# A fused attention and expert kernel: S4D set-up and vector work spread over three engines, exponentials by sequence, planner times set group by group

### What does this kernel compute?

```python
x = x + tanh(g_xattn[0]) * xattn(layernorm(x), ctx_768, ...)
x = x + tanh(g_ffn[0]) * ffn(layernorm(x), ...)

def xattn(x_text, x_vision, ...):
    scores = einsum('bthd,bghd->bhtg', Q, K) / sqrt(DH)      # 4 heads of 32, 77 keys
    topv, topi = top_k(scores, 32)
    attn = zeros_like(scores).at[bi, hi, ti, topi].set(softmax(topv))
    c_t = einsum('btg,bgd->btd', attn.mean(axis=1), x_vision @ Wv)
    x = layernorm(x_text) * (1 + mod_gate * scale_in) + mod_gate * shift_in   # FiLM from c_t
    y = s4d(x, ...)                  # K = 2 Re sum dC * exp(dtA * t), convolution by FFT
    y = y * (1 + mod_gate * scale_out) + mod_gate * shift_out
    xt = x_text + y
    xt = xt + gelu(layernorm(xt) @ W1 + b1) @ W2 + b2
    return layernorm(xt)

def ffn(x, ...):                     # 4 MLP experts (128-512-128, gelu), 4 KAN experts
    rw, sel = top_k(softmax(x @ gate_W), 2)
    # KAN: layernorm, 8 values 1 - tanh((h - grid) / 2) ** 2 each, matmul; twice
    return einsum('eth,te->th', expert_out, w_full)
```

### What does the change do?

It moves work between engines, cuts some steps in smaller ones, and gives the planner a table of times.

- From VectorE to GpSimd: `early`; nine products and sums of `s4_half`; the coarse half of `s4_pow` (four operations on 128x1024); two scalings of constants; the weights of the combination (new step `wts`).
- From VectorE to ScalarE: the 32 angle operations of `s4_args` (new step `s4_angle`, ahead of `s4_exp`); the copies of `k`; the normalising of `ln1_out` and `ln3_out` (as scale and bias, for which GpSimd makes minus mean times scale).
- Softmax: `probs_a` on GpSimd is gone. After round 0 of a sequence VectorE makes the negated, scaled maximum of its 4 heads; `probs_b` takes the exponential of one sequence, in 4 activations with that as bias, in place of one activation for 4 sequences. `probs_c` and `attn_sum` go in two halves.
- `ln1` and `ln4` give their first scale early; the second is made in steps `ln1_again` and `ln4_again`. The sum of `xnew` and `bout` moves ahead of `ln3_out` (`x2`).
- `kan_const` is cut in quarters on TensorE, layer 1 with due time KC1. The four `scores` of a group are due close together.
- `combine` of every second group goes to ScalarE (8 scalings) and GpSimd (2 sums).
- BEGIN and DUE set each group's times.

The core of the diff:

```diff
-AHEAD = 26.0
+GB = "XA"
+SCSTEP = 0.01
+BEGIN = [20.8, 62.4, 135.6, 151.5, 197.1, 269.4, 277.4, 386.3]
+DUE = [83.3, 164.1, 176.2, 235.2, 290.8, 371.8, 515.5, 576.7]
+KC1 = 110.0
...
-        part(dve, ("scores", g, b), 0.45, at(x), (pe, ("scores", g, b)), (pool, ("mask", g)), *old(pool, "attn_sum"))
+        part(dve, ("scores", g, b), 0.45, at(0.10 + SCSTEP * b), (pe, ("scores", g, b)), (pool, ("mask", g)), *old(pool, "attn_sum", 1))
         for r in range(4):
-            part(dve, ("topk", g, b, r), 1.68, at(x + 0.02 + 0.02 * r), (dve, ("topk", g, b, r - 1) if r else ("scores", g, b)))
-    part(dve, ("probs_a", g), 0.1, at(0.47), *[(dve, ("topk", g, b, 0)) for b in range(G)])
-    part(pool, ("probs_a", g), 2.3, at(0.47), (dve, ("probs_a", g)))
-    part(act, ("probs_b", g), 3.5, at(0.49), (pool, ("probs_a", g)))
-    part(dve, ("probs_c", g), 3.7, at(0.50), (act, ("probs_b", g)), *[(dve, ("topk", g, b, 3)) for b in range(G)])
-    part(pool, ("probs_c", g), 2.35, at(0.53), (dve, ("probs_c", g)))
-    part(pool, ("attn_sum", g), 2.6, at(0.54), (pool, ("probs_c", g)), *old(pe, "attn_turn"))
-    part(pe, ("attn_turn", g), 0.7, at(0.56), (pool, ("attn_sum", g)), *old(pe, "film", 3), bank="XB", reader=(act, ("attn_turn", g)))
+            part(dve, ("topk", g, b, r), 1.85 if r == 0 else 1.68, at(x + 0.02 + 0.02 * r), (dve, ("topk", g, b, r - 1) if r else ("scores", g, b)),
+                 *([(dve, ("topk", g, b - 1, 0))] if b and r == 0 else []))
+        part(act, ("probs_b", g, b), 1.5, at(x + 0.04), (dve, ("topk", g, b, 0)), *([(act, ("probs_b", g, b - 1))] if b else []))
+    for h in range(2):
+        x = 0.30 + 0.18 * h
+        part(dve, ("probs_c", g, h), 2.1, at(x), (act, ("probs_b", g, 2 * h + 1)), (dve, ("topk", g, 2 * h, 3)), (dve, ("topk", g, 2 * h + 1, 3)),
+             *([(dve, ("probs_c", g, 0))] if h else []))
+        part(pool, ("probs_c", g, h), 1.25, at(x + 0.02), (dve, ("probs_c", g, h)), *old(pe, "attn_turn"))
+        part(pool, ("attn_sum", g, h), 1.6, at(x + 0.03), (pool, ("probs_c", g, h)), *([(pool, ("attn_sum", g, 0))] if h else []))
+    part(pe, ("attn_turn", g), 0.7, at(0.54), (pool, ("attn_sum", g, 1)), *old(pe, "film", 3), bank="XB", reader=(act, ("attn_turn", g)))
...
-    part(dve, ("s4_args",), 12.5, 40.0, (act, ("s4_turn",)))
-    part(act, ("s4_args",), 5.0, 41.0, (dve, ("s4_args",)), (act, ("s4_exp",)))
-    part(dve, ("s4_pow",), 10.2, 42.0, (act, ("s4_args",)), (pe, ("b1",)), (act, ("wvf",)))
-    part(pe, ("s4_taps",), 8.3, 43.0, (dve, ("s4_pow",)))
+    part(act, ("s4_exp",), 6.2, 40.0, (act, ("s4_turn",)), (act, ("wvf",)), (act, ("s4_angle", 1)))
+    for i in range(2):
+        part(act, ("s4_angle", i), 4.2, 36.0 + i, (act, ("s4_turn",)), *([(act, ("s4_angle", 0))] if i else []))
+        part(dve, ("s4_args", i), 3.6, 37.0 + i, (act, ("s4_angle", i)))
+        part(act, ("s4_sin", i), 2.5, 41.0 + i, (dve, ("s4_args", i)), (act, ("s4_exp",)))
+    part(dve, ("s4_pow",), 2.4, 42.0, (act, ("s4_sin", 0)))
+    part(pool, ("s4_pow",), 9.8, 42.0, (act, ("s4_sin", 1)))
+    part(pool, ("consts",), 1.2, 44.0, (pe, ("b1",)), (act, ("wvf",)))
+    part(dve, ("consts",), 2.4, 44.0, (pe, ("b1",)), (act, ("wvf",)))
+    part(pe, ("s4_taps",), 8.3, 43.0, (dve, ("s4_pow",)), (pool, ("s4_pow",)))
...
-        part(pe, ("kan_const", e, 1), 4.2, 80.0 + 2.0 * e, (act, ("s4_taps",)), (pe, ("kan_const", e - 1, 1) if e else ("kan_const", 3, 0)))
+        for q in range(4):
+            part(pe, ("kan_const", e, 0, q), 1.05, 60.0 + 2.0 * e, (sp, ("late_loads", 5), 12.0),
+                 *([(pe, ("kan_const", e, 0, q - 1))] if q else [(pe, ("kan_const", e - 1, 0, 3))] if e else []),
+                 **(dict(bank=("XB", "XC")[e // 2], reader=(act, ("kan_const", e | 1, 0))) if e % 2 == 0 and q == 0 else {}))
+            part(pe, ("kan_const", e, 1, q), 1.05, KC1 + 2.0 * e, (act, ("s4_taps",)), (sp, ("late_loads", 5), 12.0),
+                 *([(pe, ("kan_const", e, 1, q - 1))] if q else [(pe, ("kan_const", e - 1, 1, 3) if e else ("kan_const", 3, 0, 3))]))
...
+        for g in range(FIRST_GROUP[c], FIRST_GROUP[c] + CHUNK_GROUPS[c]):
+            begin, due = BEGIN[g], DUE[g]
+            attention(plan, g, lambda x: begin + x * (due - begin))
...
+            def s4_angle(i):
+                act.wait_ge(stack_sb, 1)
+                if i == 0:
+                    for b in range(NB):
+                        t = act.activation(pw_r[:, b, :], stk[:, 1, :], ACT.Identity, bias=misc[:, 0:1], scale=float(b))
+                else:
+                    for k in range(NA):
+                        act.activation(pw_cs[:, 0, k, :], stk[:, 1, :], ACT.Identity, bias=quarter[:, :], scale=float(NB * k))
+                        t = act.activation(pw_cs[:, 1, k, :], stk[:, 1, :], ACT.Identity, scale=float(NB * k))
+                t.then_inc(pow_angle, 1)
...
+            def probs_b(g, b):
+                act.wait_ge(guard_ready, G * g + b + 1)
+                for h in range(H):
+                    t = act.activation(scr[:, b, h, :], scr[:, b, h, :], ACT.Exp, bias=sm16[:, 0, H * b + h:H * b + h + 1], scale=SCALE)
+                t.then_inc(exp_ready, 1)
+
+            def normalise(dst, src, i):
+                for b in range(G):
+                    t = act.activation(dst[:, b, :], src[:, b, :], ACT.Identity, bias=sml[:, 4 * i + 3, b:b + 1],
+                                       scale=sml[:, 4 * i + 1, b:b + 1])
...
+            def ln_scale(g, i, shift):
...
+                t, r, v, nb = (sml[:, 4 * i + k, :] for k in range(4))
+                if shift:
+                    if g >= 1:
+                        pool.wait_ge((x0_ready, None, n_ready)[i], g)
+                    pool.tensor_scalar(nb, mv[:, i, :, 0], -1.0, None, ALU.mult)
+                link(pool.tensor_scalar(t, mv[:, i, :, 1], EPS, None, ALU.add))
+                ins = pool.tensor_tensor(r, t, minus_half[:, :], ALU.pow)
+                if shift:
+                    link(ins)
+                    ins = pool.tensor_tensor(nb, nb, r, ALU.mult)
+                ins.then_inc(scale_ready[i], 1)
...
+            def s4_pow():
+                pool.wait_ge(pow_sin, 2)
+                pool.wait_ge(pow_exp, 2)
+                link(pool.tensor_tensor(pw_cs[:, 0], pw_cs[:, 0], stk[:, 2:3, :].broadcast_to([P, NA, D]), ALU.mult))
+                link(pool.tensor_tensor(pw_cs[:, 1], pw_cs[:, 1], stk[:, 3:4, :].broadcast_to([P, NA, D]), ALU.mult))
+                link(pool.tensor_tensor(pw_cs[:, 0], pw_cs[:, 0], pw_cs[:, 1], ALU.add))
+                pool.tensor_tensor(pw_a, pw_a, pw_cs[:, 0], ALU.mult).then_inc(coarse_made, 1)
...
+                if r == 0:
+
+                    ts(sm16[:, 0, H * b:H * b + H], top[:, b, :, 0, 0], GUARD, -SCALE, ALU.max, ALU.mult).then_inc(guard_ready, 1)
```

More of the change, by code:

```diff
@@ L915, in s4_spectrum, with kan_const @@
                 pe.matmul(O[:, D:2 * D], dft[:, 1, :], kl, start=True, stop=True).then_inc(kf_ps, 1)
-            def kan_const(e, layer):
-                if e == 0 and layer == 0:
+            def kan_const(e, layer, q):
+                if e == 0 and layer == 0 and q == 0:
                     pe.wait_ge(in_kw, 16 * 3 * NE)
@@ L1337, in h1_turn, with combine @@
                 t.then_inc(h1_sb, 1)
-            run("ACT", dict(cols=cols_, tm=tm, wvf=wvf_, c_turn=c_turn, s4_dt=s4_dt, s4_half=s4_half, s4_turn=s4_turn, s4_exp=s4_exp, s4_args=s4_args, s4_taps=s4_taps,
-                     s4_spectrum=s4_spectrum, kan_const=kan_const, x0_turn=x0_turn, q=q_, probs_b=probs_b, attn_turn=attn_turn,
+            def combine(g):
+                y = y_of[g]
+                act.wait_ge(wts_made, NGROUPS)
+                act.wait_ge(y_in[g], 32)
+                for k in range(2):
+                    for b in range(G):
+                        t = act.activation(y[:, k, b, :], y[:, k, b, :], ACT.Copy, scale=wts[:, G * g + b, k:k + 1])
+                t.then_inc(y_scaled, 1)
+            run("ACT", dict(cols=cols_, tm=tm, wvf=wvf_, c_turn=c_turn, s4_dt=s4_dt, s4_half=s4_half, s4_turn=s4_turn, s4_angle=s4_angle, s4_exp=s4_exp, s4_sin=s4_sin, s4_taps=s4_taps,
+                     s4_spectrum=s4_spectrum, kan_const=kan_const, x0_turn=x0_turn, q=q_, k=k_, probs_b=probs_b, ln1_out=ln1_out, ln3_out=ln3_out, attn_turn=attn_turn,
                      ctx=ctx_, film=film_, ht_turn=ht_turn, xmlp_a=xmlp_a, xf_turn=xf_turn, gate_b=gate_b, regs=regs, k_in=k_in,
                      m_in=m_in,
-                     tanh=tanh, square=square, hid=hid, h1_turn=h1_turn))
+                     tanh=tanh, square=square, hid=hid, h1_turn=h1_turn, combine=combine))
         @block.gpsimd
@@ new lines, in _ @@
+            run("POOL", dict(early=early, s4_half=s4_half, s4_pow=s4_pow, consts=consts,
+                     ln1=lambda g: ln_scale(g, 0, True), ln1_again=lambda g: ln_again(g, 0), ln2=lambda g: ln_scale(g, 1, False),
```

(4 more changed lines are left out.)

405 lines of the change are left out of this document (203 added, 202 removed).

### Where does the old version spend its time?

How to read it: one execution, slowest core, us unless ns; L and a number is a source line. 1 busy time by engine, 2 the same in 40 slices (tenths; PEclk the granted TensorE clock), 3 DMA queues, 4 the chain that set the end, 5 groups by cost and what they waited for, 6 DMA issues and landing times.

```text
span 1135.3 us, 21635 instructions
## 1 busy us (share of the span) xinstructions
PE 915.5 (81%) x5925; PEld 773.5 (68%) x5925; DVE 811.0 (71%) x3524; ACT 629.6 (55%) x1262; POOL 488.2 (43%) x534
## 2 busy tenths in 40 slices
PE   2778524753399998999989898989999989999980
PEld 1466312531179887877888788869888989899870
DVE  6983878948867685889977997798664664535446
ACT  1232111421077966884767586658757768668750
POOL 2023245334454642764574466454663551311330
PEclk9889755866589999999999999999999999999995
DMA  5979002100120220112021201120122211210108
GB/s 175 374 200 287 29 10 55 45 0 24 31 71 20 89 58 21 57 51 76 6 68 42 73 11 57 42 63 20 57 68 85 83 50 46 73 54 16 37 2 222
DMA packets 79361, 80.83 MB, mean 71 GB/s; under 512 B 14726, under 2 KB 57080, under 8 KB 78727
## 3 DMA queue, kind: packets, MB, share of 16 engines
q1 hardware_dynamic: 72270, 68.87, 20.4%
q0 software_dynamic: 6976, 10.57, 2.9%
...
## 4 chain that ended last, share of the span: by engine, by line
PE 46%; DVE 33%; issue 6%; POOL 5%; ACT 5%; DMA 2%; DVEq 1%; ACTq 0%; SPq 0%; POOLq 0%
PE O L1116 14%; PE Z L1112 12%; DVE left L1713 6%; DVE top L1710 4%; PE O L1139 3%; PE XB L1028 2%; ACT ring L1316 2%; DVE ring L1910 2%; PE XB L1021 2%; DMA ybuf<-yk,places 2%; ACT h L1335 2%; PE HA L1128 1%; PE V L1128 1%; PE XC L1021 1%; DVE x L1674 1%
## 5 line engine op out<-in xcount | busy, mean ns | idle before, releaser
L1116 PEld LDWEIGHTS O<-kw,ring 128*128 128x128 f32 x2144 | 261.8, 193 | 43.3 <-issue 39.0
L1116 PE MATMUL O<-kw,ring 128*128 x2144 | 270.9, 278 | 21.9 <-DVE ring L1910 20.1
L1112 PE MATMUL Z<-kw,ring 128*128 x1072 | 256.8, 384 | 1.1 <-issue 1.1
L1112 PEld LDWEIGHTS Z<-kw,ring 128*128 128x128 f32 x1072 | 198.2, 193 | 31.1 <-issue 8.1
L1910 DVE TENSOR_TENSOR ring<-ring 128x512 f32<-128x512 f32 (+1 forms) x239 | 159.1, 714 | 62.7 <-ACT ring L1316 61.5
L1316 ACT ACTIVATE ring<-h,misc 128x512 f32<-128x512 f32 (+1 forms) x272 | 187.4, 710 | 18.6 <-PE Z L1112 13.2
L1316 ACT ACTIVATE ring<-xa,misc 128x512 f32<-128x512 f32 (+1 forms) x136 | 95.2, 709 | 20.5 <-PE O L1116 18.8
L1321 ACT ACTIVATE ring<-ring 128x512 f32<-128x512 f32 (+1 forms) x169 | 104.4, 625 | 3.1
L1498 POOL DMA_INDIRECT ybuf<-ym,places x67 | 79.7, 1189 | 39.5 <-issue 20.6
L1491 POOL DMA_INDIRECT ybuf<-yk,places x67 | 67.0, 1001 | 52.5 <-DVE yk L1939 35.1
L1328 ACT ACTIVATE mg<-HA,cols 128x128 f32<-128x128 f32 x134 | 38.3, 368 | 83.5 <-PE O L1139 55.1
...
## 6 DMA issues: line engine op xcount, KB each, us to landing
mw<-in_L_ffn_mlp_W SPq DMA_DIRECT2D x71, 256.0 KB, 12.0
...
```

The source lines that it names most:

```text
L1112: t = pe.matmul(Z[b // 2][:, (b % 2) * F2:(b % 2 + 1) * F2], basis, kw0f[:, bass.ds(ek[s][b] + k * F2, F2)], start=(k == 0 and b % 2 == 0) ...
L1116: t = pe.matmul(O[:, b * D:(b + 1) * D], basis, kw1f[:, bass.ds(el[s][b] + k * D, D)], start=(k == 0 and b == 0), stop=(k == 2 * NG - 1), ...
```

### What were the times without the change?

| | |
|---|---|
| median of 3 runs | 1141.44 us (1141.17 to 1142.18) |
| the profiled execution | 1136.99 us |
| its span | 1135.3 us |
| busy: PE, PEld | 915.5 us (81%), 773.5 us (68%) |
| busy: DVE, ACT, POOL | 811.0 us (71%), 629.6 us (55%), 488.2 us (43%) |

### Faster or slower?

The kernel now needs 4.1% less time.

The changed kernel takes 1095.26 us (median of 4 runs, 1091.88 to 1099.11) against 1141.81 for the kernel before on the same chip (1141.17 to 1144.54): a ratio of 0.9589, 95% interval 0.9554 to 0.9624. Forecast: 1098. The profiled execution happens to be the slowest of the four: 1099.11, with a span of 1097.4, so it shows 37.9 us of the gain of the spans, where the medians show 46.5.

What follows compares the result with a forecast made beforehand. VectorE was taken to set the pace until the experts begin, TensorE after. Terms -7.5 - 12.6 + 4 - 2.6 - 28.4 + 4 = -43 took the profiled 1136.99 to 1094, the median to 1098 us; range 1070 to 1128.

Steps and rivals of the forecast that it cites:

- Where the kernel was bound: Before super 1's first products VectorE sets the pace; winning time at the second `route` moves the whole expert stage forward.
- nothing: Rival, chance 0.04: second `route` comes sooner but a later group's does not, so all is given back, 1141 us.
- slower: Rival, chance 0.07: ScalarE becomes the bound of the long stretch; at 3 us per wait, +25, so 1166 us.
- Less: Rival, chance 0.13: GpSimd's added work in the first 62 us gets in VectorE's way, giving 1118 to 1128 us.
- Taps and `kan_const`: Up to `modulate` of group 0: taps at 65.5, -7.5 us; one expert's quarters ahead of film, -12.6; added wait, +4.
- To the first `route`: From `modulate` of group 0 to the first `route`: -2.6 us, bounds -8 and +6.6.
- First to second `route`: VectorE's list holds 17 rounds instead of 30; 73 us of work at an unchanged share of waits: -28.4 us.
- the optimist's end: First to second `route`: only 10 us of waits stay, 83 us, -39; used in the rival "more", chance 0.10.
- The long stretch: From super 1 on, ScalarE gets 46 us more work, felt at 9%: +4 us, bounds +18 and -10.
- The end: With half the `combine` groups elsewhere the last takes the same time: 0, bounds -6 and +3 us.
- A table load: ScalarE: 14 more loads at 1.28 us, no drain; the skill page's 1.38 us drain would raise the sum by 2.

Runs made afterwards that it cites:

- e5: Changed kernel with KC1 = 50 instead of 110, putting all four experts of `kan_const` layer 1 ahead of film: 1108.98 us.
- e4: Changed kernel with the four coarse power operations moved from GpSimd back to VectorE: 1100.27 us.
- e8: Changed kernel with two more exponentials, into a tile nothing reads, on ScalarE behind each sequence's exponentials in groups 3 to 7: 1111.53 us.
- e1: Kernel before with only the table of times by group (BEGIN, DUE), no work moved: 1125.29 us.
- e12: The changed kernel run once more, unaltered, to see the spread of its runs: 1093.41 us.
- e7: Changed kernel with exponentials by sequence only for groups 0 and 1, and four sequences in one step from group 2 on: 1101.32 us.

### Why was the prediction right, and where it was not?

- **Where the kernel was bound.** Right: the experts begin 56 us sooner because VectorE's list up to the second `route` became shorter and three experts of `kan_const` left the way to film (e5), and nothing later gave all of it back. The rival "nothing" falls with the points of the table and "slower" with the 0.18 us per wait. "Less" falls with the time; its mechanism is there, but beside the coarse powers, the one part that was tested (e4), VectorE lost 5.0 us just as it was rid of 4.9. The other moves of the front were not undone one by one, so each one's share of the gain stays open.
- **Taps and `kan_const`.** Right in size. Taps at 65.94 (65.5 forecast), but what let them start was the other engine: TensorE was free at 64.26 and stood 1.67 us more, until GpSimd's last power ended at 65.83, not near 62. That the two ends lie so close is luck. `kan_const` measured by itself at 10.9 us at `modulate` and about 14 at the end (12.6 forecast); film ends at 91.4, `modulate` starts at 92.80 (91).
- **To the first `route`.** -0.3 for -2.6, inside its bounds, but not for the reason given. Only one more round lies in this stretch (17 for 16); the others came ahead of `modulate`. VectorE's work here fell from 60.1 to 52.4 us, and its waits grew from 11.4 to 18.8, above all 8.6 us at 145.59 for group 1's film and 6.1 at 133.61 for group 0's MLP.
- **First to second `route`.** The step that failed by size: I took waits at the share that they had before, 21.8%, on 73 us of work. Measured: 67.1 us of work and 10.6 us of waits, 13.6%. The 10 us that I had found by following the lists, and set aside as the optimist's end, were right. Waits were not a fixed share. Before, one wait was more than half of the 26.5 us: VectorE's list had nothing to do while TensorE and ScalarE ran group 1's MLP. In the new list eight rounds of top-k and half of `probs_c` stand there. The work was 6 us under the 73 of the sum, which left out the normalising into `x` that went to ScalarE (L1674, 4.2 us in this stretch before). The step behind the MLP, before and after:

```profile
254.02 0.69 DVE L1774 TENSOR_TENSOR x<-XB,x 128x512 f32<-128x512 f32 x1 [14.39 <-PE XB L1028]
```
```profile
207.34 0.69 DVE L1867 TENSOR_TENSOR x<-XB,x 128x512 f32<-128x512 f32 x1 [1.13 <-PE XB L1050]
```

- **The long stretch.** The amounts were right (ScalarE 604.7 for 605 forecast, 24 loads for 10, 1.1 us for a sequence where I took 1.0), the reason for the +4 was not. I took a mean, 9%, from ScalarE's share of the chain before. A share of the chain says what the present load costs, not what the next microsecond costs: e8 priced that at 60% or more, by which 46 us would be 28. Measured were 6 to 14 us, with the waits on VectorE 11.6 us lower. Nor need it be ScalarE's: TensorE's waits grew by 8.3 us, and by 5.9 with the table alone (e1), which moves no work, so how much the added work brought is open. In the run shown 6.5 of the 14.3 us are TensorE's own busy time, 744.7 for 738.3 with the same 5050 products, at a granted clock of 0.98 for 0.99; the rest are waits. Both other traces of the same order have 789 us, +6.
- **The end.** The term was 0 and is +3.9 in the run shown (+2.8 in e12, 33.4 for 30.6): I costed the sums on GpSimd at their length alone and VectorE's half at 2.31 a group. Beside one another VectorE's took up to 6.47, and two sends of the other half stand behind VectorE's last on SyncE (1092.43 and 1092.98).
- **A table load.** In the trace after the activation starts 0.02 us behind its load (121.46 + 1.28, then 122.76), as before. The drain that the Trainium skill adds in "ScalarE: Activation LUTs", "What ACT_TABLE_LOAD costs", shows in none of these runs, and e7, with 18 loads less, was not faster.
